# Attention on one core: v's projections and transposes at later slots of a turn, score pieces from slot 10 instead of 19

**Trace summary.** The page is one execution under the profiler, slowest core; times in us unless marked ns, Lnnn a source line. Parts: engine busy times, 40 slices in busy tenths (PEclk is TensorE's granted clock), DMA queues, the critical chain, the costliest instruction groups (busy, mean ns, idle before and its releaser), DMA issues. The chain is left out here.

```text
span 1001.4 us, 12087 instructions
## 1 busy us (share of the span) xinstructions
PE 785.0 (78%) x4182; PEld 456.6 (46%) x4197; DVE 651.1 (65%) x1044; ACT 410.1 (41%) x597; POOL 508.7 (51%) x367
## 2 busy tenths in 40 slices
PE   2454455799999899998999989977278878878764
PEld 0222224566465564564645646443134444444431
DVE  3999993371863728538286382741139999999994
ACT  2333332104435244253443534535146555555542
POOL 3978854104756757558465584748412433333311
PEclk9999999759999999999999999989588999999995
DMA  6334451506023060240601405700141112110000
GB/s 191 85 106 138 142 176 56 126 2 158 1 61 89 12 168 2 49 100 12 169 1 37 114 11 142 280 12 11 33 135 42 43 53 59 37 43 22 11 21 32
DMA packets 43823, 74.74 MB, mean 75 GB/s; under 512 B 9453, under 2 KB 20871, under 8 KB 43639
## 3 DMA queue, kind: packets, MB, share of 16 engines
q1 hardware_dynamic: 38375, 59.85, 20.5%
q0 software_dynamic: 5392, 14.16, 5.6%
HBM read 31.63 MB, written 16.92 MB: 48 GB/s over the span
## 5 line engine op out<-in xcount | busy, mean ns | idle before, releaser
L856 POOL TENSOR_TENSOR attn_probs<-attn_probs 128x2048 f32<-128x2048 f32 (+3 forms) x80 | 259.7, 3246 | 119.8 <-PE attn_outT L923 85.1
L1062 DVE TENSOR_REDUCE attn_part_max<-attn_work 128x1 f32<-128x512 f32 (+3 forms) x384 | 191.7, 547 | 96.1 <-PE attn_work L906 76.2
L1013 ACT ACTIVATE attn_probs<-attn_scoresT 128x1024 f32<-128x1024 f32 (+1 forms) x192 | 151.1, 811 | 143.2 <-PE attn_scoresT L965 105.2
L903 PE MATMUL attn_work<-attn_k_stack,attn_q_stack 96*128 96x512 f32 (+3 forms) x384 | 144.4, 437 | 15.4 <-DVE attn_part_max L1062 8.3
L880 PE MATMUL attn_work<-xT,attn_w 128*128 128x512 f32 x576 | 146.0, 407 | 1.3 <-DVE attn_w L1053 1.3
L962 PE MATMUL attn_scoresT<-attn_q_stack,attn_k_stack 98*128 98x512 f32 (+3 forms) x384 | 127.7, 408 | 11.0 <-ACT attn_probs L1013 7.8
L1440 PE MATMUL feed_gu<-xT,feed_xT 128*128 128x352 bf16 x512 | 94.6, 345 | 43.4 <-DVE feed_gu_sb L1337 43.4
L880 PEld LDWEIGHTS attn_work<-xT,attn_w 128*128 128x128 f32 x576 | 109.7, 196 | 31.1 <-issue 9.1
L903 PEld LDWEIGHTS attn_work<-attn_k_stack,attn_q_stack 96*128 96x128 f32 x384 | 76.7, 208 | 75.0 <-issue 38.0
L962 PEld LDWEIGHTS attn_scoresT<-attn_q_stack,attn_k_stack 98*128 98x128 f32 x384 | 74.8, 205 | 34.0 <-ACT attn_probs L1013 17.9
L1440 PEld LDWEIGHTS feed_gu<-xT,feed_xT 128*128 128x128 bf16 x512 | 52.3, 106 | 82.1 <-DVE feed_gu_sb L1337 51.2
(11 more groups left out here) (115 smaller groups left out, 1163.9 us busy)
## 6 DMA issues: line engine op xcount, KB each, us to landing
attn_q_stack<-attn_qk SPq DMA_DIRECT2D x96, 128.0 KB, 2.9
attn_k_stack<-attn_qk POOLq DMA_DIRECT2D x64, 128.0 KB, 4.6
h_scratch<-prep_hid SPq DMA_DIRECT2D x16, 256.0 KB, 2.0
attn_k_stack<-attn_qk SPq DMA_DIRECT2D x32, 128.0 KB, 4.0
attnT_scratch<-attn_attnT SPq DMA_DIRECT2D x16, 256.0 KB, 2.4
feed_attn_in<-attnT_scratch SPq DMA_DIRECT2D x16, 256.0 KB, 2.8
feed_h_in<-h_scratch SPq DMA_DIRECT2D x16, 256.0 KB, 2.7
out_dram<-feed_y SPq DMA_DIRECT2D x16, 256.0 KB, 2.0
```

What stands on the lines that cost most here:

```text
L856: pool.tensor_tensor(sums_at(s), sums_at(s), probs[:, PROBS_SLOT[s], :, 0:nq], ALU.add).then_inc(probs_added, 1)
L903: mm = pe.matmul(bank[:, 0:nk], q_stack[b][0:3 * HD, h, t * P:(t + 1) * P], k_stack[b][0:3 * HD, h, k0:k0 + nk], start=True, stop=not diag ...
L1013: act.activation(probs[:, PROBS_SLOT[s], hp * 2:hp * 2 + 2, 0:nq], scoresT[hp][:, :, 0:nq], ACT.Exp, scale=SM_SCALE).then_inc(probs_made, 1)
L1062: dve.tensor_reduce(part_max[:, k0 // C, h, t:t + 1], work[u][:, 0:nk], AX_X, ALU.max, negate=True).then_inc(work_free[u], 1)
```

**Old kernel.**

- median of three runs: 1003.08 us
- the profiled execution: 1003.2 us, span 1001.4 us
- TensorE matmul busy: 785.0 us (78%)
- VectorE / ScalarE / GpSimd busy: 651.1 / 410.1 / 508.7 us
- mean granted TensorE clock: 0.928
- TensorE's waits at L903 (score pieces), 100 to 700 us: for VectorE's L1062: 8.3 us in 28 waits
- the same: released by "issue" (nothing that the profile shows): 3.2 us, one wait
- TensorE's waits at L910 for VectorE's L1075: 12.3 us in 8 waits
- issue to landing of one q stack transfer, turn 6: 2.3 / 2.6 / 3.4 us (min / median / max)

**Computes.**

```python
def _L0_attn_ref(x, W_qkv, W_out):
    ...
    qkv = jnp.einsum('btc,fc->btf', x, W_qkv)
    q, k, v = jnp.split(qkv, 3, axis=-1)
    ...
    att = jnp.einsum('bhqd,bhkd->bhqk', q, k) / jnp.sqrt(jnp.float32(D))
    causal = jnp.tril(jnp.ones((T, T), dtype=bool))
    att = jnp.where(causal[None, None], att, -jnp.inf)
    att = jax.nn.softmax(att, axis=-1)
    out = jnp.einsum('bhqk,bhkd->bhqd', att, v)
    out = out.transpose(0, 2, 1, 3).reshape(B, T, C)
    return jnp.einsum('btc,oc->bto', out, W_out)
```

**Patch.** Two constants of `attend` are changed. v's two projections go from slots 6 and 9 to 12 and 20, its two transposes from 12 and 14 to 28 and 34. The four weight pieces "w", placed in the slots behind the last of them, move from 15 to 18 to 35 to 38. The 48 score pieces are spread over slots 10 to 45 instead of 19 to 45. The load of `feed`'s weights, which stands behind the first "vt" of the last preparation, moves with that piece.

```diff
     STACKED = [("q", (0, 1, 2)), ("k", (0,)), ("k", (1, 2))]
     RQ = 4
     Q_SLOTS = [0, 1]
-    V_SLOTS = [6, 9, 12, 14]
-    FIRST_SCORES = 19
+    V_SLOTS = [12, 20, 28, 34]
+    FIRST_SCORES = 10
```

**Forecast.** TensorE's in-order stream was taken to set the pace in the attention turns, so its standing still counts. The sum was 1003 + 55 + 8 - 5 + 2 = 1063 us; the forecast was 1060 us, range 1040 to 1085.

**Outcome.** Change in run time: +7.6%.

The changed kernel takes 1080.16 us (median of four runs, 1078.06 to 1082.36) against 1003.8 us for the kernel before beside it: a ratio of 1.0764, 95% interval 1.0728 to 1.0801. The profiled execution has a span of 1080.6 us (1001.4 before) with the same 12087 instructions. Matmul busy time rose from 785.0 to 802.0 us though no matmul was added, and the mean granted clock fell from 0.928 to 0.896.

A forecast was written before the change was run, and what follows sets the result against it.

The forecast's parts named there:

- the prediction's main step: At the first score piece TensorE stands about 7.8 us for q's stack transfers, in seven turns: 55 us.
- The opening half turn: Preparation without attention work, where TensorE waited 3.2 us before: it waits about 8 us more.
- The thinner score stream gives back about 5 us: In the score pieces: at most the waits for the running maximum, 8.3 us in all, come back, say 5.
- The clock: On TensorE: the stall may also lower the granted clock; no size given, not added to the sum.
- The feed weights' later load costs perhaps 2 us: Load from slot 28, close before the small loads of the maxima on the same queue: perhaps 2 us.
- ScalarE and VectorE, let ahead by the stall, repay it: Shorter waits later in the turn, with thinner scores, repay the stall: about 1000 us; same 0.03, faster 0.03.

**Why the prediction was right, and which step was short.**

The changed kernel took 1080.2 us where 1060 was forecast, within the stated range of 1040 to 1085. The main cause, which was also the prediction's main step: TensorE runs its pieces in order, and the first score piece (the scores that are made once more, for the maxima) needs q's stack, which twelve DMA transfers build. They are issued over 7.5 to 8.4 us, and in the changed kernel the first score piece could start 10.8 to 14.4 us after q's last projection. The kernel before covered this with v's two projections, about 6 us, and other attention work. The change took v away from there and put the first score piece at slot 10, so TensorE stands. The forecast was 7.8 us in each of seven turns, 55 us; the trace shows 10.4, 6.8, 8.0, 6.8, 9.3, 7.7 and 6.8, in sum 55.8 us. That the sum agrees so well is partly luck. The forecast was read from the last of these turns, where the stall came out 1.0 us shorter: the transfers were issued in 7.5 us instead of 8.1 and landed 2.3 us after their issue instead of 2.6. The first, third and fifth turn, in which the next attention weights are loaded just ahead of q's transfers, made up for it, as the transfers landed 3.3 to 5.9 us after their issue there. With two thirds of q's transfers left out in six of the eight preparations, the stall in these turns fell from 45.4 to 14.7 us and the kernel from 1080.2 to 1043.3 us. With 24 extra matmuls in front of the wait in each preparation, some 45 us of work, it took no longer (1074.5 us): TensorE had been idle there.

Point by point:

- "The opening half turn", which has preparation alone, "waits about 8 us more": it held roughly. The wait went from 3.2 to 12.9 us, 9.7 more, and the head of the program grew by 7.1 us.
- "The thinner score stream gives back about 5 us": it gave back less. TensorE's wait for the running maximum went from 8.3 to 6.5 us, and the early, thinner stream had a price of its own, in the next but one point.
- The clock was named and left out of the sum, without a size or a reason, and this is the largest term that was missing. TensorE's granted clock fell from 1.00 to 0.50 during a stall and stayed there for the work behind it, so v's projection took 4.41 us instead of 3.06 in the last of these turns. Matmul busy time in the seven turns rose from 416.2 to 434.4 us, 18.2 us for the same work. The extra matmuls in the stall brought the turns' clock from about 0.90 to about 0.95 and the seven turns from 515.1 to 506.7 us in the two traces, so about half of the term came back with them, though the times of the two kernels overlap within their intervals. Stalls of up to 4.1 us were left, and the clock still fell: behind one of 2.9 us it was 0.56 to 0.58.
- The end of a turn was missing too: TensorE's wait there for VectorE's maxima rose from 12.3 to 17.8 us, as VectorE's last small operations took up to 1.3 us beside GpSimd's additions instead of at most 0.5. This is small in the changed kernel but large where the early pieces stand without the long stall: with v back in its old slots and the score pieces early, the kernel took 1049.6 us, where the stall alone had suggested 1008 to 1022. There the waits at the turn's end were 24.7 us, and the clock cost 18.9 us in the seven turns. With GpSimd's additions halved this kernel took 1001.1 us, and the kernel before 986.1 us, so early pieces cost 46 us with full additions and 15 with halved ones. That they let the later steps run into GpSimd's additions fits this; it is inferred.
- "The feed weights' later load costs perhaps 2 us": it did not show. The longest wait for the rows of maxima that share the queue was 2.8 us (3.2 before), and what follows the turns became 1.2 us shorter.
- "ScalarE and VectorE, let ahead by the stall, repay it": they did not. TensorE's idle time in a turn of the kernel before was 2.9 to 5.6 us, 25.5 us in all seven (the forecast had about 3 us in each, from one turn), too little to repay 55.8 us.

The sum for the seven turns is 55.8 (stalls) + 18.2 (clock) + 5.5 (end of the turn) = 79.5 us, against 73.3 measured; the 6 us between are smaller waits that went away, such as those for VectorE at the other score pieces (11.4 us before, 6.5 after). The head adds 7.1 us, and what follows the turns takes 1.2 off. The prediction's own terms add up to 1063 us, not 1060. They came near the measured time because its largest term was right; the 18.2 us of clock were covered by the range and not by the sum. Moving v's pieces alone costs 29 us and early score pieces alone 46 us, which adds up to about the 76 us of both, but the shares come from different places: stalls of 16.6 and 15.3 us in the seven turns when alone, 55.8 together. How much GpSimd's additions cost in the changed kernel with both was not tried.

**What to carry to other kernels.**

In an in-order stream, independent work between a transfer's issue and its first use is not filler: before it is moved, compare the time at which the stream would come to the use with the time of the landing. The two rows of the trace (last issue plus landing, end of the work that is left) gave this stall to 1 us in the turn they were read from; other turns differed by up to 3.6 us from that one, so read the landing in each kind of turn. To the stall add what the clock does behind it. That is no fixed share: 18.2 us on 55.8 us of stall here, 11.7 on 16.6 with v late alone, and nothing on 16.3 with early score pieces and halved additions. And where work is spread more evenly, look which engine the denser part may have been hiding, here GpSimd's additions.

**What the runs showed that was not expected.**

- Short stalls came with a lower clock too. Behind one of 2.7 us (score pieces early, v in its old slots) the granted clock was 0.58 and then 0.50 in the next two stretches of 4 us; behind one of 2.9 us (extra matmuls in the stall) it was 0.56 and 0.58.
- A cast of 128x32 elements on VectorE took 2.27 us instead of 0.18 beside an addition on GpSimd, and ended within 0.1 us of it. With the additions halved it took 0.18 us in every turn.
- GpSimd's additions, off TensorE's path by the shares of busy time (51%), cost the old schedule 18.5 us: halving them brought 1004.7 to 986.1 us. Of the 17.6 us between the two profiled spans only 2.9 came in the seven turns that prepare a next one; 13.1 came behind them, in the last turn, which has no preparation woven in, and in what follows it.
